# Ten stages in one block: per-stage stops replaced by counts, neighbouring stages at opposite ends of on-chip memory, first loads asked for before the stage before has ended

**Profile.** One profiled execution on the slowest core, in us unless ns is written; L12 is line 12 of the kernel. 1 busy time (PEld: TensorE's weight loads), 2 busy tenths in 40 slices (PEclk: granted clock), 3 DMA queues, 4 the chain that ended last, 5 costly groups with the idle time before them and its releaser, 6 DMA issues. The chain is left out here.

```text
span 3844.9 us, 79689 instructions
## 1 busy us (share of the span) xinstructions
PE 3077.6 (80%) x23892; PEld 2198.6 (57%) x23892; DVE 2760.5 (72%) x7214; ACT 2539.9 (66%) x5664; POOL 1310.0 (34%) x1673
## 2 busy tenths in 40 slices
PE   6749987778996376888685898888787888888788
PEld 3427666447885264666453566666554566666545
DVE  6856665755665665888677888888654788888666
ACT  6737775544664244777575788888654788888755
POOL 0011220574443112333232444444321444444433
PEclk8869997898998697999898999999999899999999
DMA  4122333332223425655312000000011000000021
GB/s 155 54 90 87 94 92 102 103 105 65 63 62 123 135 85 170 180 174 171 111 63 82 14 20 22 19 16 22 27 49 52 17 20 22 19 16 22 17 81 55
DMA packets 170821, 276.49 MB, mean 72 GB/s; under 512 B 26043, under 2 KB 100965, under 8 KB 169957
## 3 DMA queue, kind: packets, MB, share of 16 engines
q1 hardware_dynamic: 133588, 145.28, 12.9%
q0 software_dynamic: 36864, 119.18, 9.2%
q10 hardware_dynamic: 176, 9.58, 0.7%
HBM read 196.43 MB, written 87.11 MB: 74 GB/s over the span
## 5 line engine op out<-in xcount | busy, mean ns | idle before, releaser
L2130 POOL TENSOR_TENSOR window_P<-window_P,window_rec 128x512 f32<-128x512 f32 x256 | 265.8, 1038 | 574.1 <-DVE window_rec L2323 574.1
L2250 ACT ACTIVATE window_P<-window_pS,window_bias,window_rn 128x128 f32<-128x128 f32 x1024 | 371.8, 468 | 5.7 <-DVE window_bias L2356 2.8
L2138 POOL TENSOR_TENSOR window_rot<-window_A,window_B 128x512 f32<-128x512 f32 x256 | 326.0, 1273 | 129.1 <-DVE window_B L2310 129.1
L2189 PE MATMUL window_pS<-window_kTm,window_qT 128*128 128x256 f32 x1024 | 268.5, 385 | 0.0
L2319 DVE TENSOR_REDUCE window_total<-window_P 128x4 f32<-128x512 f32 x256 | 175.5, 686 | 108.6 <-ACT window_P L2250 108.6
L2280 ACT ACTIVATE window_PT<-window_pT 128x512 f32<-128x512 f32 x256 | 139.1, 596 | 171.6 <-PE window_pT L2199 171.6
L1654 DVE SCALAR_TENSOR_TENSOR moe_Hf<-moe_pU,moe_act_g 128x512 f32<-128x512 f32 x208 | 143.3, 689 | 141.2 <-PE moe_pU L1404 85.9
L1513 ACT ACTIVATE moe_act_g<-moe_pG 128x512 f32<-128x512 f32 x208 | 125.7, 604 | 154.4 <-PE moe_pG L1404 107.3
L2189 PEld LDWEIGHTS window_pS<-window_kTm,window_qT 128*128 128x128 f32 x1024 | 199.5, 195 | 36.9 <-issue 1.1
L1338 POOL DMA_INDIRECT expert_rows<-moe_y,moe_xt x144 | 150.9, 1048 | 168.2 <-ACT moe_y L1469 133.0
L741 DVE TENSOR_REDUCE cross_top<-cross_pS 128x4 f32<-128x308 f32 x256 | 121.6, 477 | 118.8 <-PE cross_pS L559 110.8
(11 more groups left out here) (371 smaller groups left out, 9842.8 us busy)
## 6 DMA issues: line engine op xcount, KB each, us to landing
cross_bias<-in_bias POOLq DMA_DIRECT2D x64, 616.0 KB, 5.1
geglu_x<-tokens SPq DMA_DIRECT2D x48, 256.0 KB, 2.7
expert_slots<-in_empty_slots ACTq DMA_DIRECT2D x1, 9360.0 KB, 32.7
moe_xt<-expert_slots SPq DMA_DIRECT2D x36, 260.0 KB, 2.8
cross_x<-tokens SPq DMA_DIRECT2D x32, 256.0 KB, 3.1
cross_xr<-tokens SPq DMA_DIRECT2D x32, 256.0 KB, 2.9
moe_X<-expert_rows SPq DMA_DIRECT2D x16, 512.0 KB, 4.6
ffn_x<-tokens SPq DMA_DIRECT2D x32, 256.0 KB, 2.7
```

Of the source, the lines that this page charges most:

```text
L2130: nc.gpsimd.tensor_tensor(P[i][:, h, :], P[i][:, h, :], rec[:, h].unsqueeze(2).to_broadcast([S, 4, S]), ALU.mult).then_inc(p_normed, 1)
L2138: nc.gpsimd.tensor_tensor(rot[j][i][:, :, :], A[j][:, :, :], Bm[j][:, :, :], ALU.add).then_inc(rot_done, 1)
L2189: last = nc.tensor.matmul(pS[j][:, 2 * c:2 * c + 2, :], qT[:, 2 * j + c, :], kTm[:, 2 * j + c, :, :], start=False, stop=(c == 1), skip_gro ...
L2250: nc.scalar.activation(P[i][:, h, :], pS[h // 4][:, h % 4, :], ACT.Exp, bias=bias[:, h:h + 1], scale=rn[i][:, h:h + 1]).then_inc(exp_done, 1)
```

**Starting point.**

| What | Before |
|---|---|
| time, median of 3 | 3853.31 us |
| profiled execution, its own time | 3846.43 us |
| span of that execution | 3844.9 us |
| TensorE matmul busy | 3077.6 us (80%) |
| VectorE busy | 2760.5 us (72%) |
| ScalarE busy | 2539.9 us (66%) |
| GpSimd busy | 1310.0 us (34%) |
| mean granted TensorE clock | 0.931 of full speed |

**Reference program.**

```python
x = _layernorm(x + _L0_attn_ref(x, ...))    # log-space linear recurrence
x = _layernorm(x + _L0_xattn_ref(x, ctx))   # cross attention, 16 heads, 77 keys
x = _layernorm(x + _L0_ffn_ref(x, ...))     # 8 experts, top 2, and a shared one
x = _layernorm(x + _L1_attn_ref(x, ...))    # one-head attention
x = _layernorm(x + _L1_xattn_ref(x, ctx, bias, ...))  # cross attention with bias, then a feed-forward
x = _layernorm(x + _L1_ffn_ref(x, ...))     # twice: window attention, GEGLU
```

**Patch.** All stages' programs go into one block. `Phase` no longer closes a block, clears or meets at a barrier: each engine, at the end of its part of a stage, drains and adds one to a count of its own (`leave`), and at the start of the next it waits by these counts (`enter`): until all others have left the stage two before, and on TensorE also until ScalarE and VectorE have left the stage just before, whose PSUM it writes. Stages take SBUF from the left and from the right end in turn, so SyncE can ask for a stage's constants and first groups while the stage before still runs. Groups 0 and 1 wait for one store of the stage before in their buffer, group 2 for all of its stores (`arrived`). GpSimd clears the semaphores of the stage two before.

```diff
+class Chain:
+    def __init__(self, nc):
+        self.nc, self.count, self.last, self.live = nc, 0, None, []
+        self.left = {e: nc.alloc_semaphore(f"left_{e}") for e in ENGINES}
+        self.cleared = nc.alloc_semaphore("cleared")
+    def close(self):
+        held = [s for phase in self.live for s in phase.sems] + list(self.left.values()) + [self.cleared]
+        self.nc.clear_and_free_semaphores(held)
+        self.nc.all_engine_barrier()
 class Phase:
...
     def __exit__(self, *e):
         self.stack.__exit__(*e)
-        self.nc.clear_and_free_semaphores(self.sems)
-        self.nc.all_engine_barrier()
+        self.chain.count, self.chain.last = self.index + 1, self
+        self.chain.live.append(self)
     def sb(self, name, shape, dt=F32):
-        return self.stack.enter_context(self.nc.sbuf_tensor(f"{self.name}_{name}", shape, dt))
+        return self.stack.enter_context(self.nc.sbuf_tensor(f"{self.name}_{name}", shape, dt, side=self.side))
...
-    def block(self):
-        return self.stack.enter_context(self.nc.Block())
+    def wait_left(self, eng, who, count):
+        for e in who:
+            if count > 0:
+                eng.wait_ge(self.chain.left[e], count)
+    def enter(self, eng, me):
+        self.wait_left(eng, [e for e in ENGINES if e != me], self.index - 1)
+        if self.index >= 3:
+            eng.wait_ge(self.chain.cleared, self.index - 2)
+        if me == "pe":
+            self.wait_left(eng, ("act", "dve"), self.index)
+        if me == "pool" and self.index >= 2:
+            self.nc.clear_and_free_semaphores(self.chain.live.pop(0).sems)
+            eng.sem_inc(self.chain.cleared, 1)
+    def leave(self, eng, me):
+        eng.drain()
+        eng.sem_inc(self.chain.left[me], 1)
+    def arrived(self, eng, g):
+        if self.previous and isinstance(g, int):
+            if g < 2:
+                eng.wait_ge(self.previous.stored[g], 16)
+            elif g == 2:
+                for u in range(2):
+                    eng.wait_ge(self.previous.stored[u], 16 * (NG // 2))
```

A window stage on SyncE; every engine of every stage gets the same first and last line:

```diff
         @block.sync
         def _(sp):
+            ph.enter(sp, "sp")
             load_constants(ph, sp, pairs)
             for g, u in groups(sp):
                 if there(g - 2):
                     sp.wait_ge(xt_ready, (g - 1) * GB)
+                ph.arrived(sp, g)
                 sp.dma_start(x[u][:, :, :], x_in[g, :, :, :]).then_inc(loaded[u], 16)
...
+            ph.leave(sp, "sp")
```

```diff
 # experts, SyncE
             for g in range(NG):
-                sp.dma_start(X[:, g * GB:(g + 1) * GB, 0:D], x_in[g, :, :, :]).then_inc(loaded[g], 16)
...
+                sp.wait_ge(ph.previous.stored[g % 2], 16 * (g // 2 + 1))
+                if g >= 4:
+                    sp.wait_ge(loaded[g % 4], 16 * (g // 4))
+                sp.dma_start(X[:, g * GB:(g + 1) * GB, 0:D], x_in[g, :, :, :]).then_inc(loaded[g % 4], 16)
+            ph.wait_left(sp, ("pool", "pe", "act", "dve"), ph.index)
+            sp.dma_start(wst[0][0][:, :], t_in["w1_experts"][:, E_R]).then_inc(w_loaded[0], 16)
...
 # attention, SyncE, GpSimd, ScalarE, VectorE
+            ph.wait_left(sp, ("pe",), ph.index)
...
 # build
+    chain = Chain(nc)
+    with nc.Block(no_gpsimd_drain=True) as block:
...
+    chain.close()
```

More of the change, by code:

```diff
@@ L55, in had, with __init__ @@
     return not isinstance(g, int) or g >= depth
+ENGINES = ("sp", "pool", "pe", "act", "dve")
+class Chain:
[7 more added lines that the diff above has]
+        self.nc.all_engine_barrier()
 class Phase:
-    def __init__(self, nc, name):
-        self.nc, self.name, self.stack, self.sems = nc, name, ExitStack(), []
+    def __init__(self, chain, name):
+        self.chain, self.nc, self.name, self.stack, self.sems = chain, chain.nc, name, ExitStack(), []
+        self.index, self.previous = chain.count, chain.last
+        self.side = ("left", "right")[self.index % 2]
     def __enter__(self):
@@ L136, in load_constants, with phase_recurrence @@
     return 16 * len(pairs)
-def phase_recurrence(nc, x_in, x_out, w_gates, w_out, ident_in, eps_in, empty_in, slots_out):
+def phase_recurrence(chain, block, x_in, x_out, w_gates, w_out, ident_in, eps_in, empty_in, slots_out):
     HID = 256
     NC = HID // 128
-    with Phase(nc, "rec") as ph:
+    nc = chain.nc
+    with Phase(chain, "rec") as ph:
         sb, ps, sem = ph.sb, ph.ps, ph.sem
@@ L180, in phase_recurrence @@
         norm = Norm(ph, "norm", eps[:, 0:1])
-        block = ph.block()
         NCONST = 4
@@ L202, in _ @@
             pool.wait_ge(slots_emptied, 16)
+            ph.leave(pool, "pool")
         @block.tensor
         def _(pe):
+            ph.enter(pe, "pe")
             pe.wait_ge(ph.consts_in, 16 * NCONST)
@@ L240, in _ @@
                     project(g - 1, 1 - u)
+            ph.leave(pe, "pe")
         @block.scalar
         def _(act):
+            ph.enter(act, "act")
             nc.scalar.preload_act_table_set(LN_EXP)
@@ L298, in _ @@
                     norm.act_rstd(nc, act, g - 2)
+            ph.leave(act, "act")
         @block.vector
         def _(dve):
+            ph.enter(dve, "dve")
             def clamp_and_total(g):
@@ L370, in _ @@
                     residual(g - 1, 1 - u)
+            ph.leave(dve, "dve")
 QG = 4
@@ L391, in late_steps, with phase_cross_turned @@
     yield NG + 2, 0
-def phase_cross_turned(nc, name, x_in, x_out, ctx_in, w_q, w_k, w_v, w_out, ident_in, frame_in, consts_in, bout_in):
+def phase_cross_turned(chain, block, name, x_in, x_out, ctx_in, w_q, w_k, w_v, w_out, ident_in, frame_in, consts_in, bout_in):
+    nc = chain.nc
     q_mem = [nc.dram_tensor(f"{name}_q_halves{u}", (D, 2, GT), F16, kind="Internal").ap() for u in range(2)]
     k_mem = [nc.dram_tensor(f"{name}_k_halves{u}", (D, 2, K4), F16, kind="Internal").ap() for u in range(2)]
-    with Phase(nc, name) as ph:
+    with Phase(chain, name) as ph:
         sb, ps, sem = ph.sb, ph.ps, ph.sem
@@ L454, in _ @@
         def _(sp):
+            ph.enter(sp, "sp")
+            load_constants(ph, sp, const_pairs)
             for g in range(2):
+                ph.arrived(sp, g)
                 sp.dma_start(x[g][:, :, :], x_in[g, :, :, :]).then_inc(loaded[g], 16)
                 sp.dma_start(ctxT[g][:, :], ctx_in[g, :, :]).then_inc(loaded[g], 16)
[L458 to L461, removed]
+            for u in range(2):
+                sp.dma_start(K[u][:, :, :, :], frame_in).then_inc(frame_loaded, 16)
             for g, u in steps(sp):
@@ L761, in _, with phase_cross_biased @@
                             low_halves(g, u, b, t)
-def phase_cross_biased(nc, name, x_in, x_out, ctx_in, w_q, w_k, w_v, w_out, ident_in, frame_in, bias_in, modes):
+            ph.leave(dve, "dve")
+def phase_cross_biased(chain, block, name, x_in, x_out, ctx_in, w_q, w_k, w_v, w_out, ident_in, frame_in, bias_in, modes):
+    nc = chain.nc
     q_mem = [nc.dram_tensor(f"{name}_q_halves{u}", (D, 2, GT), F16, kind="Internal").ap() for u in range(2)]
     k_mem = [nc.dram_tensor(f"{name}_k_halves{u}", (D, 2, K4), F16, kind="Internal").ap() for u in range(2)]
-    with Phase(nc, name) as ph:
+    with Phase(chain, name) as ph:
         sb, ps, sem = ph.sb, ph.ps, ph.sem
@@ L792, in phase_cross_biased @@
         frame_loaded, set_up = sem("frame_loaded"), sem("set_up")
-        loaded, r_loaded, q_written, k_written, q_in, k_in, bias_loaded = (
-            [sem(f"{n}{u}") for u in range(2)] for n in ("loaded", "r_loaded", "q_written", "k_written", "q_in", "k_in", "bias_loaded"))
+        loaded, r_loaded, q_written, k_written, q_in, k_in, bias_loaded, bias_first = (
+            [sem(f"{n}{u}") for u in range(2)] for n in ("loaded", "r_loaded", "q_written", "k_written", "q_in", "k_in", "bias_loaded", "bias_first"))
         prep_ready, xt_copied, k_high, k_low, q_high, q_low, v_copied = (
@@ L824, in phase_cross_biased, with bias_wait @@
         ADDED = [t for t in range(QUADS) if modes[t] != "pe"]
+        def bias_wait(m, b):
+            if isinstance(m, int) and m < 2:
+                return bias_first[m], 16
+            return bias_loaded[b % 2], (m - b % 2) * 8
         def read_wait(m, t):
@@ L839, in _ @@
         def _(sp):
+            ph.enter(sp, "sp")
+            load_constants(ph, sp, const_pairs)
             for g in range(2):
+                ph.arrived(sp, g)
                 sp.dma_start(x[g][:, :, :], x_in[g, :, :, :]).then_inc(loaded[g], 16)
                 sp.dma_start(ctxT[g][:, :], ctx_in[g, :, :]).then_inc(loaded[g], 16)
[L843 to L846, removed]
+            for u in range(2):
+                sp.dma_start(K[u][:, :, :, :], frame_in).then_inc(frame_loaded, 16)
+            for i in range(2):
+                sp.dma_start(bias[i][:, :, :], bias_in[0, i, :, :, :]).then_inc(bias_first[i], 16)
             for g, u in steps(sp):
@@ L888, in _ @@
                     sp.dma_start(xr[w][:, :, :], x_in[p, :, :, :]).then_inc(r_loaded[w], 16)
+            ph.leave(sp, "sp")
         @block.gpsimd
```

(98 more changed lines are left out.)

46 lines of the change are left out of this document (24 added, 22 removed).

**Predicted.** No engine was taken to bound the kernel at the nine seams, where everything stands still. 84 us at seven seams and 37 at the experts and attention made 121 us off, hence 3730 us, between 3690 and 3785.

**Outcome.** Faster: a run takes 3.3% less time than it did.

The changed kernel takes 3726.6 us, the median of four runs (3721.1 to 3736.0), against 3853.49 us before, a median of four as well (3848.95 to 3854.89): 126.9 us less. The ratio is 0.9672, with a 95% interval of 0.966 to 0.9684.

The account below looks back on a forecast made before the run.

Parts of the forecast that it names:

- The mechanism: At the nine seams between stages no engine bounds the kernel; everything stands still, and asking early recovers 121 us together.
- The split of the seam between the first GEGLU and the second window: Of 17.4 us there, about 5.3 for last store, block's end and barrier, 12.1 for asking and landing of constants.
- The handover by counts: At the seams, waiting until ScalarE and VectorE have left PSUM stays, some 1 to 3 us with the counts.
- A window seam keeps some 6 us for GpSimd: GpSimd must see its last store land, then fill and cast: 6 us; a window seam gives about 11 of 17.4.
- 13 us at each cross attention: Gain taken for the seam into each cross attention, 13 us, part of the 84 us at seven seams.
- 12 us for the feed-forward: Gain taken for the seam into the feed-forward, 12 us, part of the 84 us at seven seams.
- 12 us for each GEGLU: Gain taken for the seam into each GEGLU stage, 12 us, part of the 84 us at seven seams.
- 37 us for the seams into the experts and the attention: These two seams have the same stop: 12 to 15 us each, with some 10 more from group loads, about 37.
- 10 of them from the experts' sixteen group loads: Moving the experts' sixteen group loads into the stage before was to gain some 10 us.
- A higher clock at each start: A shorter stop may keep TensorE's clock up a little at each stage's start; no size given.
- The feared fall to 0.89: Without pauses the granted clock falls from 0.931, lengthening 3077 us of matmul time by some 140, ending near 3865 us.

**Why the prediction was right in its sum, and where its parts were off.**

The prediction was 3730 us, between 3690 and 3785; the time is 3726.6. The main cause, as measured: the first loads of a stage, and GpSimd's last store and drain ahead of them, no longer stand between two stages. With only SyncE's early asking undone, so that the loads are asked for when all engines have left, GpSimd with its stores landed and its drain done, the kernel takes 3848.2 us, against 3853.5 before and 3726.6 with the change. All else in the change, one block without barriers above all, is thus worth 5.4 us net, with an interval of 1.5 to 8.9. The other 121.6 us fall in two parts. Not to wait for GpSimd before asking is 52.0 us (3848.2 to 3796.2): with that wait, the last stores had landed 24.4 us after VectorE's end, summed over nine seams, and GpSimd's drains took 27.1 more. Asking during the stage before, so that the loads have landed when it ends, is 69.6 (3796.2 to 3726.6). The parts depend on what goes first: with the loads asked for early and only a common stop put back the kernel takes 3768.0 us, so that the early asking is worth 80.2 there and the wait for GpSimd 41.4.

- **The mechanism: at each seam everything stands still while loads are asked for and land. Right.** Nine seams fell from 144.2 to 23.7 us, by 120.5; the prediction's sum was 121.
- **The split of the seam between the first GEGLU and the second window, 5.3 us for the last store, the block's end and the barrier, 12.1 for asking and landing. Right, but the largest pieces of the 5.3 are the store and GpSimd's drain.** In the kernel before, the store had landed 2.6 us after VectorE's end, GpSimd's drain in the block's end took 1.36 us, and what is left, the clearing and the barrier mostly, is 1.4. With the late asking put back and no barrier, this seam had 4.3 us to the first asking and 12.0 from there.
- **The handover by counts, 1 to 3 us. Too large:** TensorE, or in the feed-forward VectorE, starts 0.4 us after VectorE's end at six seams.
- **A window seam keeps some 6 us for GpSimd, which sees its last store land and then fills and casts. Right, with a drain in it that was not named:** 6.6 and 6.8 us stay, and the seams gave 11.0 and 10.6 where 11 was said. At the second window GpSimd's store goes out at 2876.63 and its first fill starts at 2881.28, 4.65 us later: 2.3 to landing, 1.35 of drain, and about 1 of waits and clearing. The Trainium skill, DMA: Bandwidth & Descriptors, section "Anatomy of one DMA — SWDGE (gpsimd) path", puts a transfer at about 2.0 us fixed, mostly the receipt that the last byte has landed, and the bytes at 436 GB/s; for 256 KB that is an estimate of 2.6 us, and the trace agrees to 0.3 us for this store.
- **13 us at each cross attention. Wrong by size at the first:** it gave 7.7, the second 14.8, 1.8 more than said. The first has GpSimd's fills ahead of its first matmul, as the windows have; the second waits for its fills only at its value products. The prediction had put GpSimd's path to the window seams alone. The seam between recurrence and cross attention in the changed kernel's timeline:

```profile
247.45 0.54 POOL L250 DMA_DIRECT2D tokens<-rec_xo  x1 [6.25 <-DVE rec_xo L175]
251.30 1.32 POOL L558 MEMSET cross_V<- 77x1472 f32 x1 [3.31 <-issue]
...
254.28 0.20 POOL L564 MEMSET cross_V<- 77x64 f32 x1
254.73 1.36 PE L599 MATMUL cross_pPrep<-cross_ctxT,cross_wk 128*128 128x308 f32 x2 [11.83 <-POOL cross_V L564]
```

  The last store goes out at 247.45 and lands after 2.3 us, the drain takes 1.37, the fills run from 251.30 to 254.48, and TensorE starts at 254.73.
- **12 us for the feed-forward. Too small:** 19.7 were won there (20.1 to 0.4). It had been read as a wait with a tail of the stage before in it. But the stop ahead of the asking is the longest of all there, as the timeline of the kernel before and the view of GpSimd's drain in the block's end show:

```profile
1899.57 0.57 POOL L916 DMA_DIRECT2D tokens<-cross_R  x1 [7.70 <-DVE cross_R L1137]
1909.71 1.03 SPq L135 DMA_DIRECT2D ffn_w<-in_L_xattn_W  x2
```

```profile
L74 POOLq DRAIN  x1: 6592/6592/6592, 1902.1 to 1902.1; - x1
```

  The store has landed 2.3 us after its request; the drain behind it takes 6.59 us, where it is 1.36 behind a window. The seam as it is now:

```profile
1848.87 0.29 DVE L1220 TENSOR_TENSOR cross_R<-cross_pFM,cross_xr 128x128 f32<-128x128 f32 x1 [1.28 <-PE cross_pFM L1095]
1849.60 0.87 DVE L158 BATCH_NORM_STATS2 ffn_norm_stats<-ffn_x 128x6 f32<-128x128 f32 x4 [0.44 <-issue]
1850.06 0.57 POOL L995 DMA_DIRECT2D tokens<-cross_R  x1 [7.72 <-DVE cross_R L1220]
```

- **12 us for each GEGLU. Too small by 1.4 and 2.1:** the seams gave 13.4 and 14.1.
- **37 us for the seams into the experts and the attention, 10 of them from the experts' sixteen group loads. The 10 were wrong.** The two seams gave 29.2 us (14.8 and 14.4). With fourteen of the group loads put back behind the seam the kernel took 3722.7 us, no more than the 3726.6: a group takes 2.45 us to turn and a load goes out in less than 1, so compute sets the pace, and moving these loads gains nothing.
- **A higher clock at each start. Not shown:** the granted clock rose from 0.931 to 0.945 on the mean, but the stages between the seams are 3692.9 us long against 3688.5, so nothing was won by it. The feared fall to 0.89, with a time near 3865 us (its own terms, 3853 less 121 and plus 140, give 3872), did not come.

The missed parts cancel: 5.3 too much at the first cross attention and 7.8 at the experts and the attention, against 7.7 too little at the feed-forward, 3.5 at the GEGLUs and 1.8 at the second cross attention. That the sum lands within 4 us is luck in part, and says less about its terms than it seems to.

**What to carry to other kernels.**

At a stop between two stages, ask which of its parts costs: the meeting of the engines, the last store's landing, the drain of the engine that stored, or the loads behind it. Here all but the waiting and the loads was worth 5.4 us in 3853, the wait for GpSimd's store and drain 52.0, about half of it the drain, and the loads 69.6. So the room for a second stage's buffers, which lets SyncE run ahead, was what paid most. The Trainium skill, DMA: Bandwidth & Descriptors, section "Rules for kernel authors", says to issue a transfer early and to wait for it late; the 69.6 us agree. What stays at a seam is then the engine that both ends one stage and sets up the next: GpSimd holds 21.3 of the 23.7 us that are left (7.9, 6.6 and 6.8).

**What the runs showed of the hardware that was not expected.**

A handover by counts, with the engines drained, costs 0.4 us from VectorE's end to the next stage's first instruction (TensorE's, in the feed-forward VectorE's own), at six of nine seams. Without the nine barriers and clearings the first asking comes 8.1 us earlier in sum, though the seams lasted 13.8 to 20.1 us each.

GpSimd's drain at the end of a stage differs by stage. In the kernel before, from the store's request to the first asking it was 4.8 us behind a window (3645.70 to 3650.51) and 10.1 behind the biased cross attention (1899.57 to 1909.71). Both stores landed after 2.3 us, as all nine last stores there did; the drain took 1.36 us in the one case and 6.59 in the other. It took 6.60 behind the first cross attention, 4.64 behind the experts and 2.67 behind the attention. With only the common stop put back, the seam behind the biased cross attention was the longest too, at 9.9 us with a drain of 6.42. Why the drain takes so long there stays open, and no run leaves it out.

With a stage's first loads asked for late, the biased cross attention was 9.0 and 9.7 us longer (443.2 and 443.9 against 434.2). Most of that is one transfer: the stage's first keys on their way to device memory, asked for while key frames and biases were in flight, took 10.7 and 9.7 us to land, where they took 2.0 with the loads early.
